# A four-stage decoder block: attention scores computed a second time by key, with their operands laid out through DRAM

## The chip, the cores and the metric

One core of one Trainium2 chip runs the whole program. The time is that of the device in microseconds, from launch to end; the median of three runs is given with the lowest and the highest. One execution was taken with the hardware profiler, and all rows below come from it.

## What is computed

Input is x of 16 batches of 128 tokens and 256 features, all float32. Four attention blocks, each followed by a normalisation, are chained with two mixtures of experts:

```
x1 = norm(x  + causal_attention(x))                # CAUSAL
x1 = norm(x1 + experts chosen by itok, of ctx)     # experts0
x2 = norm(x1 + gated, scaled attention(x1))        # SCALED
x3 = norm(x2 + routed experts(x2))                 # routing, slots
x4 = norm(x3 + attention with rotary q, k(x3))     # ROTARY
x5 = norm(x4 + attention to ctx(x4))               # CROSS
out = norm(x5 + shared and routed experts(x5))     # experts1
```

An attention has 16 heads of 16 features: for each head softmax(q k^T / 4) v, with keys after the query masked in CAUSAL, then a projection by a 256 x 256 matrix, the residual and the normalisation. Scores must be more exact than one pass with operands rounded to fp32r gives. So each q and k is split into a high part (rounded to fp32r) and a low part (the rest).

## The kernel before, in words

All four attentions are made by one function, `attention(stage, kept, prefetch)`, which writes one instruction stream for each engine, all with explicit semaphores. There is no scheduler: the order on an engine is the order in which `step(p, a, c, l)` is written, and a step works on four batches at once: p (projection of q, k, v), a (scores), c (weighted values) and l (residual and normalisation, one batch later each). `attention_steps` calls it NB + 3 = 19 times.

What a batch passes through:

- p: x is loaded (`load`, L375), transposed on TensorE, multiplied by wqkv (L477, or L473 and L474 in CROSS; v at L492 or L489). VectorE writes qk. ScalarE makes the high parts (L592, L593), VectorE the low part of k (L675), GpSimd the low part of q (L749).
- a: TensorE transposes four tiles each of kparts, qhigh and qlow (L422, the line of all transposes). ScalarE and VectorE lay the transposed k on the diagonal of kdiag (L413), so that one product of 128 x 512 gives the scores of four heads, queries in partitions. `scores` makes two such products for each of four groups, with qhT (L522) and qlT (L523), ahead of them the mask in CAUSAL (L521). VectorE takes the row maximum (L707), ScalarE the exponentials, 16 of 128 x 128, each with its maximum as bias (L549).
- c: the probabilities are transposed to have the keys in partitions, sixteen transposes (`probs_to_keys`), copied by VectorE (L703), and multiplied with v (`weighted_values`, L538).
- l: the output is transposed back (oT, L597), divided by its sum (L690, L695), transposed (attT, L561), projected (`product`, L509), added to xb (L714, xb by GpSimd at L746), and normalised (L718 to L734; the root by GpSimd at L754).

SyncE only loads x and ctx four batches ahead, prefetches weights for the next stages (L387) and stores the result (L381). GpSimd also fills the buffer routed_dram (L771) and splits a bias in CAUSAL.

Of the kernel before, what the change touches and what calls it, by code (L numbers as in the profile page):

```python
# [25 lines left out]
F32 = mybir.dt.float32  # L26
# [8 lines left out]
P = 128  # L35
NB = 16
# [22 lines left out]
class At:  # L59


    def __init__(self, stage, b):
        self.b, self.n, self.half, self.p, self.q = b, b + NB * stage, b // 2, b % 2, b % 4


def at(stage, b):
    return At(stage, b) if 0 <= b < NB else None


# [5 lines left out]


def attention_steps(eng, stage, step):

    for b in range(NB + 3):
        step(*(at(stage, b - back) for back in range(4)))  # L80


def program(nc, t, out):
    ctx = ExitStack()
    with ctx:
# [13 lines left out]
        routed = dram("routed_dram", [SLOTS * P, ROW])  # L99
        bias_parts = dram("bias_parts_dram", [E, 2, HID + D])  # L100
# [8 lines left out]
        QKB, VB, OTB, TB = bank[0], bank[1], bank[2], bank[3]  # L109
        SB = [bank[4], bank[5]]  # L110
        PTB = [bank[6], bank[7]]
# [4 lines left out]
        maskq = sb("maskq", [P, HG, P], BF16)  # L116
        minus_half = sb("minus_half", [P, NB])
        cosb = sb("cosb", [P, DK // 2])
        sinb = sb("sinb", [P, 2, DK // 2])

        v = [sb(f"v_{i}", [P, H, HP]) for i in range(2)]
        wqkv = sb("wqkv", [P, 4, KT, 3 * D])
        wo = sb("wo", [P, 4, KT, D])
        gatew = sb("gatew", [P, KT, D])
        bqkv = sb("bqkv", [P, 2, 3 * D])
        bout = sb("bout", [P, 4, D])
        scalew = sb("scalew", [P, D])
        gateb = sb("gateb", [P, D])
        n1g = sb("n1g", [P, D])
        n1b = sb("n1b", [P, D])  # L130
# [3 lines left out]
        wlog = sb("wlog", [P, KT, E])  # L134
        blog = sb("blog", [P, E])
        n2g = sb("n2g", [P, D])
        n2b = sb("n2b", [P, D])
        ones = sb("ones", [P, P])
        lower = sb("lower", [P, P])
        ascend = sb("ascend", [P, E])  # L140
        descend = sb("descend", [P, E])
        iotas = sb("iotas", [P, E, NB])
        slotn = sb("slotn", [P, SLOTS, E])
        keepmask = sb("keepmask", [P, E, NB])
        pair = sb("pair", [2, P], F32R)


# [5 lines left out]
        qkv_made = sem("qkv_made")  # L153
        qkT_made = sem("qkT_made")
        s_made = sem("s_made")
        probsT_made = sem("probsT_made")
        av_made = sem("av_made")
        o_made = sem("o_made")
        attT_made = sem("attT_made")
        proj_made = sem("proj_made")  # L160
        xT_kept = sem("xT_kept")
        probs_kept = sem("probs_kept")
        high_kept = sem("high_kept")
        qT_kept = sem("qT_kept")
        kT_kept = [sem(f"kT_kept_{i}") for i in range(2)]
        oT_kept = sem("oT_kept")
        attT_kept = sem("attT_kept")
        qk_kept = sem("qk_kept")
        klow_kept = sem("klow_kept")
        qlow_kept = sem("qlow_kept")  # L170
        v_kept = sem("v_kept")
        max_kept = sem("max_kept")
        probsT_kept = sem("probsT_kept")
        rden_done = sem("rden_done")
        att_kept = sem("att_kept")
        res_done = sem("res_done")
        ln_step = sem("ln_step")
        ln_done = sem("ln_done")
        xb_done = sem("xb_done")
        rstd_done = sem("rstd_done")  # L180
        kdiag_cleared = sem("kdiag_cleared")
        passed = sem("passed")

# [45 lines left out]
        x2_copied = sem("x2_copied")  # L229
        row_meta = sem("row_meta")  # L230
# [46 lines left out]
        maskf = start.enter_context(nc.sbuf_tensor("maskf", [P, P], F32))  # L277
        consts = [(ident[:], t["ident"]), (maskf[:], t["maskq"]), (wqkv[:, CAUSAL], t["wqkv"][:, CAUSAL]), (wo[:, CAUSAL], t["wo"][:, CAUSAL])]
# [11 lines left out]
        with nc.Block() as block:  # L290
# [8 lines left out]
            @block.vector  # L299
            def _(dve):  # L300

                dve.wait_ge(loaded, LOADED)
                dve.tensor_copy(identb[:], ident[:])
                dve.tensor_copy(maskq[:], maskf[:].unsqueeze(1).broadcast_to([P, HG, P]))

            @block.gpsimd
            def _(pool):
# [3 lines left out]
                for i in range(2):  # L311
                    pool.memset(v[i][:], 0.0).then_inc(init, 1)
                pool.wait_ge(init, 5)
                for i in range(2):
                    pool.memset(v[i][:, :, DK:DK + 1], 1.0).then_inc(init, 1)
                pool.wait_ge(init, 7)
# [7 lines left out]

        def attention(stage, kept, prefetch):
# [5 lines left out]

            x = [sb(f"x_{i}", [P, D]) for i in range(2)]
            cx = [sb(f"cx_{i}", [P, P]) for i in range(2)]
            xb = [sb(f"xb_{i}", [P, D]) for i in range(4)]
            xT = sb("xT", [P, KT + 1, P])

            qk = sb("qk", [P, 2, H, DK])
            kparts, qhigh, qlow = (sb(n, [P, H, 2, DK], F32R) for n in ("kparts", "qhigh", "qlow"))  # L340
            qhT, qlT = (sb(n, [P, NG, P], F32R) for n in ("qhT", "qlT"))
            kdiag = sb("kdiag", [P, NG, HG, P], F32R)
            negmax = sb("negmax", [P, NG, HG])
            probs = [sb(f"probs_{g}", [P, HG, P]) for g in range(NG)]
            probsT = [sb(f"probsT_{i}", [P, HG, P]) for i in range(2)]
# [4 lines left out]
            y = sb("y", [P, D])  # L350
# [18 lines left out]
            def attention_sp(sp, stage):  # L369
# [13 lines left out]
                for b in range(4):  # L383
                    if stage in X_IN:
                        load(at(stage, b))
# [1405 lines left out]
```

## Time and profile before

| | |
|---|---|
| median of 3 runs | 1698.25 us (1696.06 to 1698.65) |
| the profiled execution | 1690.62 us, span of its instructions 1688.8 us |
| TensorE busy | 1491.5 us (88%), mean granted clock 0.950 |
| VectorE, ScalarE, GpSimd busy | 1196.0, 788.0, 423.9 us |
| moved by DMA | 65.81 MB, mean 39 GB/s |
| CAUSAL, experts0 | to 222.5, to 597 us |
| SCALED, routing and slots | to 831.5, to 1053 us |
| ROTARY, CROSS, experts1 | to 1274.5, to 1474, to 1689 us |

The profiled execution's own time is 7.6 us below the median. Busy time of an engine is the time in which at least one of its instructions ran. PEclk is the TensorE clock that was granted, as a share of 2.4 GHz. The DMA share is the mean busy share of the core's 16 DMA engines.

### The profile page before, as it was taken

To read this page: it belongs to the slowest core of one execution; us is meant where nothing else is said; L and a number is where in the kernel's file an instruction comes from. 1 tells how busy PE (TensorE), PEld (TensorE's weight loads), DVE (VectorE), ACT (ScalarE), POOL (GpSimd) and SP (SyncE) were. 2 spreads that over 40 slices of the span, in tenths; PEclk is the share of its full clock that TensorE was granted. 3 is DMA by queue.
4 is the path that set the end of the run, shared out by engine and by line. 5 is a ranking of instruction groups with operands and counts; after the bars stand their busy time and mean duration, and the time that the engine had idled before them with its cause. 6 is when DMAs were issued, how large, how long until landed. Compare 5 with 4: busy or idle time off the path is not lost. (4 is left out here: it accounts for less than half of the span.)

```text
span 1688.8 us, 30010 instructions
## 1 busy us (share of the span) xinstructions
PE 1491.5 (88%) x9760; PEld 1119.3 (66%) x9761; DVE 1196.0 (71%) x2551; ACT 788.0 (47%) x2075; POOL 423.9 (25%) x523
## 2 busy tenths in 40 slices
PE   6999989999999979999627886799996999779997
PEld 4666678998998946666424453466664677568886
DVE  4888864555455668888324776699995999767777
ACT  4677732122112157777303342567665777523332
POOL 2222131111010012233234776121111222260000
PEclk9999989999999989999758998899998999989999
DMA  5330010000010040000122120000003000000000
GB/s 174 121 117 15 1 51 26 25 12 26 11 37 0 0 199 11 11 10 10 63 96 56 57 67 26 17 20 26 20 17 123 20 20 16 1 1 1 13 14 25
DMA packets 37252, 65.81 MB, mean 39 GB/s; under 512 B 8068, under 2 KB 26501, under 8 KB 36364
## 3 DMA queue, kind: packets, MB, share of 16 engines
q1 hardware_dynamic: 33164, 51.82, 9.3%
q0 software_dynamic: 3968, 12.48, 2.0%
q8 instruction: 64, 1.05, 0.3%
q14 instruction: 56, 0.46, 0.1%
HBM read 45.54 MB, written 19.66 MB: 39 GB/s over the span
## 5 line engine op out<-in xcount | busy, mean ns | idle before, releaser
L549 ACT ACTIVATE probs<-bank,negmax 128x128 f32<-128x128 f32 x1024 | 288.3, 385 | 74.4 <-DVE negmax L707 74.2
L749 POOL TENSOR_TENSOR qlow<-qk,qhigh 128x512 fp32r<-128x512 f32 x64 | 82.1, 1282 | 533.4 <-ACT qhigh L593 533.4
L939 ACT ACTIVATE hid_high<-bank 128x512 fp32r<-128x512 f32 x128 | 76.6, 598 | 273.8 <-PE bank L894 273.8
L969 DVE SCALAR_TENSOR_TENSOR hid_low<-bank,hid_high 128x512 fp32r<-128x512 f32 x128 | 87.6, 689 | 140.2 <-ACT hid_high L939 137.6
L707 DVE TENSOR_REDUCE negmax<-bank 128x4 f32<-128x512 f32 x256 | 171.3, 683 | 16.5 <-PE bank L523 16.4
L703 DVE COPY probsT<-bank 128x512 f32<-128x512 f32 x256 | 169.7, 686 | 14.3 <-PE bank L422 12.5
L422 PE MATMUL bank<-ident,probs 128*128 128x128 f32 x1024 | 150.3, 280 | 0.0
L908 PE MATMUL bank<-wb_high,hid_high 128*128 128x256 f32 x512 | 144.4, 282 | 0.0
L910 PE MATMUL bank<-wb_high,hid_low 128*128 128x256 f32 x512 | 144.3, 282 | 0.0
L909 PE MATMUL bank<-wb_low,hid_high 128*128 128x256 f32 x512 | 144.1, 281 | 0.0
L522 PE MATMUL bank<-kdiag,qhT 128*128 128x512 f32 x256 | 129.9, 508 | 2.4 <-ACT probs L549 2.1
L422 PEld LDWEIGHTS bank<-ident,probs 128*128 128x128 f32 x1024 | 111.5, 141 | 25.4 <-issue 23.2
L538 PEld LDWEIGHTS bank<-probsT,v 128*32 128x32 f32 x2048 | 43.1, 108 | 90.0 <-issue 56.8
L538 PE MATMUL bank<-probsT,v 128*32 128x128 f32 x2048 | 99.3, 283 | 3.2 <-DVE probsT L703 1.2
L892 PE MATMUL bank<-xT_high,wa_high 128*128 128x512 f32 x256 | 101.3, 396 | 0.0
L523 PE MATMUL bank<-kdiag,qlT 128*128 128x512 f32 x256 | 101.1, 395 | 0.0
L893 PE MATMUL bank<-xT_low,wa_high 128*128 128x512 f32 x256 | 101.1, 395 | 0.0
L894 PE MATMUL bank<-xT_high,wa_low 128*128 128x512 f32 x256 | 101.0, 395 | 0.0
L477 PE MATMUL bank<-wqkv,xT 128*128 128x512 f32 x192 | 95.8, 624 | 4.3 <-ACT xT L573 4.3
L909 PEld LDWEIGHTS bank<-wb_low,hid_high 128*128 128x128 f32 x512 | 96.5, 189 | 1.3
L908 PEld LDWEIGHTS bank<-wb_high,hid_high 128*128 128x128 f32 x512 | 96.4, 188 | 1.3
L910 PEld LDWEIGHTS bank<-wb_high,hid_low 128*128 128x128 f32 x512 | 96.5, 188 | 0.0
(272 smaller groups left out, 3452.9 us busy)
## 6 DMA issues: line engine op xcount, KB each, us to landing
routed_dram<-fill POOLq DMA_DIRECT2D x1, 5934.0 KB, 21.0
t_row<-routed_dram SPq DMA_DIRECT2D x23, 258.0 KB
w_raw<-in_wa SPq DMA_DIRECT2D x8, 512.0 KB, 3.2
w_raw<-in_wb SPq DMA_DIRECT2D x8, 512.0 KB, 3.2
wa<-in_wa SPq DMA_DIRECT2D x1, 4096.0 KB, 12.2
wb<-in_wb SPq DMA_DIRECT2D x1, 4096.0 KB, 22.0
x<-x_dram SPq DMA_DIRECT2D x32, 128.0 KB, 2.1
wqkv<-in_wqkv SPq DMA_DIRECT2D x1, 2304.0 KB, 9.3
```

The costliest lines, as they stand in the source:

```text
L422: ins = pe.transpose(dst[:, k * P:(k + 1) * P], src_of(k), ident[:])
L522: pe.matmul(s[:], qhT[:, g, :], kdiag[:, g], start=stage != CAUSAL, stop=False)
L523: pe.matmul(s[:], qlT[:, g, :], kdiag[:, g], start=False, stop=True).then_inc(s_made, 1)
L538: ins = pe.matmul(OTB[HP * r:HP * (r + 1), g * P:(g + 1) * P], v[c.p][:, HG * g + r, :], probsT[g % 2][:, r, :], start=True, stop=True, sk ...
L549: ins = act.activation(probs[g][:, r, :], SB[g % 2][:, r * P:(r + 1) * P], ACT.Exp, bias=negmax[:, g, r:r + 1])
L703: dve.tensor_copy(probsT[g % 2][:].rearrange("p r q -> p (r q)"), PTB[g % 2][:]).then_inc(probsT_kept, 1)
L707: dve.tensor_reduce(negmax[:, g, :], SB[g % 2][:].rearrange("p (r k) -> p r k", r=HG), AX.X, ALU.max, negate=True).then_inc(max_kept, 1)
L892: pe.matmul(z[:], wah[u][:, k, w], xTh[:, k, cols(g)], start=k == 0, stop=False)
L893: pe.matmul(z[:], wah[u][:, k, w], xTl[:, k, cols(g)], start=False, stop=False)
L908: pe.matmul(o, hidh[i % 2][:, c, w], wbh[u][:, c, :], start=c == 0, stop=False)
L909: pe.matmul(o, hidh[i % 2][:, c, w], wbl[u][:, c, :], start=False, stop=False)
L910: ins = pe.matmul(o, hidl[i % 2][:, c, w], wbh[u][:, c, :], start=False, stop=c == HC - 1)
```

## The change

The probabilities are no longer transposed. Instead the scores are made a second time with the keys in partitions, so that the exponentials come out as the next product wants them. The maxima, found on the scores by query, enter this second product as two more rows of its operands (the high and the low part of the negated maximum against rows of ones), so no bias is needed and an exponential takes 512 columns at once.

Both products use the same layout, with 128 rows j, s, d, q: two halves j, four slots s (high x high, low q with high k, high q with low k, and the units and maxima), 16 features d. To get from the transposed q and k (rows d, q and heads in columns) to this layout, a batch goes through DRAM: ScalarE and VectorE write the three tiles qkh, qlkh and qhkl, SyncE writes each by one DMA into `parts` (three DRAM buffers, taken in turn), and reads the rows of k and of q back in the next step. GpSimd copies the halves of these rows onto the diagonals kdi and qdi. VectorE's and ScalarE's split maxima are transposed by TensorE and put into qdi by four small DMAs which ScalarE issues. Prefetches are now issued by ScalarE too, two a step.

A batch now spans seven steps (p, h, r, a, c, l, m) of NB + 6 = 22. The host reorders the columns of wqkv and what belongs to them. Besides, the fill of routed_dram moves from CAUSAL to experts0, and the load of wb from the prefetches of SCALED to `routing`; v has five buffers in place of two. `m_put` and the other new semaphores are waited on as shown.

```diff
+        parts = [dram(f"parts_dram_{i}", [2, 4, DK, 4, 2 * D]) for i in range(3)]
...
+            qkh, qlkh, qhkl = ([sb(f"{n}_{i}", [P, 2 * D], F32R) for i in range(2)] for n in ("qk_high", "q_low_k_high", "q_high_k_low"))
+            qpl = [sb(f"q_plain_{i}", [P, 4, D], F32R) for i in range(2)]
+            kpl = [sb(f"k_plain_{i}", [P, 4, D], F32R) for i in range(3)]
+            qdi, kdi = ([sb(f"{n}_diag_{i}", [P, 2, 4, D], F32R) for i in range(2)] for n in ("q", "k"))
...
+            def plain_rows(i, which):
+
+                return parts[i].rearrange("j s d q n -> (j s d) q n")[:, :, which * D:(which + 1) * D]
...
+                def put_parts(a):
+
+                    if a.b >= 3:
+                        before = Bt(stage, a.b - 3)
+                        sp.wait_ge(q_in[before.p], 16 * (before.u + 1))
+                        sp.wait_ge(k_in[before.p3], 16 * (before.u3 + 1))
+                    for slot, tile in enumerate((qkh, qlkh, qhkl)):
+                        if slot == 0:
+                            sp.wait_ge(hi_kept, a.n + 1)
+                        if slot == 1:
+                            sp.wait_ge(lo_kept, 2 * a.n + 2)
+                            sp.wait_ge(dup_kept, 2 * a.n + 2)
+                        sp.dma_start(parts[a.p3][:, slot].rearrange("j d q n -> j (d q) n"), tile[a.p][:].bitcast(F32)).then_inc(parts_out[a.p3], 16)
+
+                def plain(a):
+
+                    sp.wait_ge(parts_out[a.p3], 48 * (a.u3 + 1))
+                    if a.b >= 3:
+                        sp.wait_ge(kd_made, 2 * a.n - 4)
+                        sp.wait_ge(st_made, 4 * a.n - 8)
+                    sp.dma_start(kpl[a.p3][:].bitcast(F32), plain_rows(a.p3, 1)).then_inc(k_in[a.p3], 16)
+                    if a.b >= 2:
+                        sp.wait_ge(s_made, 4 * a.n - 4)
+                        sp.wait_ge(qd_made, 2 * a.n - 2)
+                    sp.dma_start(qpl[a.p][:].bitcast(F32), plain_rows(a.p3, 0)).then_inc(q_in[a.p], 16)
...
+                for s in range(STEPS):
+                    h, r, m = at(s - 1), at(s - 2), at(s - 6)
+                    if r:
+                        plain(r)
+                    if s >= 1 and at(s + 1) and stage in X_IN:
+                        load(at(s + 1))
+                    if h:
+                        put_parts(h)
+                    if m and stage in X_OUT:
+                        store(m)
...
+                def pair_products(to, g, plain, diag, mask, inc):
+                    beta, up = g // 2, g % 2
+                    for v_ in range(2):
+                        q = 2 * up + v_
+                        n = slice(beta * P, (beta + 1) * P)
+                        o = to[:, v_ * D:(v_ + 1) * D]
+                        if stage == CAUSAL:
+                            pe.matmul(o, identb[:], mask[:, 0:2, :], start=True, stop=False)
+                        ins = pe.matmul(o, plain[:, q, n], diag[:, :, q, n], start=stage != CAUSAL, stop=True)
+                    ins.then_inc(inc, 1)
...
+                def scores_by_key(c, g):
+                    if g == 0:
+                        pe.wait_ge(k_in[c.p3], 16 * (c.u3 + 1))
+                        pe.wait_ge(qd_made, 2 * c.n + 2)
+                        pe.wait_ge(m_put[c.p], 64 * (c.u + 1))
+                    wait(pe, pT_kept, 4 * c.n + g - 1)
+                    pair_products(PT[g % 2], g, kpl[c.p3], qdi[c.p], maskk, st_made)
...
+                def numerators(c, g):
+                    act.wait_ge(st_made, 4 * c.n + g + 1)
+                    wait(act, av_made, 4 * c.n + g - 3)
+                    act.activation(pT[g][:].rearrange("p r q -> p (r q)"), PT[g % 2][:], ACT.Exp, scale=float(DK) ** -0.5).then_inc(pT_kept, 1)
...
+                        act.copy(qkh[h.p][:], QK[:]).then_inc(hi_kept, 1)
+                        act.wait_ge(hi_kept, h.n + 1)
+                        high = qkh[h.p][:].bitcast(F32)
+                        act.copy(qlkh[h.p][:, D:2 * D], high[:, D:2 * D]).then_inc(dup_kept, 1)
+                        act.copy(qhkl[h.p][:, 0:D], high[:, 0:D]).then_inc(dup_kept, 1)
...
+                        for j in range(2):
+                            for k, m in enumerate((mTh, mTl)):
+                                row = 64 * j + 48 + k
+                                act.dma_start(qdi[a.p][row:row + 1, j].rearrange("a q (b n) -> a (q b) n", b=2).bitcast(F32),
+                                              m[a.p][8 * j:8 * j + 8].bitcast(F32)).then_inc(m_put[a.p], 16)
...
+                        pool.tensor_copy(kdi[r.p][0:64, 0], kpl[r.p3][0:64].bitcast(F32)).then_inc(kd_made, 1)
...
+                        pool.tensor_copy(kdi[r.p][64:128, 1], kpl[r.p3][64:128].bitcast(F32)).then_inc(kd_made, 1)
...
+                        pool.tensor_copy(qdi[r.p][0:64, 0], qpl[r.p][0:64].bitcast(F32)).then_inc(qd_made, 1)
...
+                        pool.tensor_copy(qdi[r.p][64:128, 1], qpl[r.p][64:128].bitcast(F32)).then_inc(qd_made, 1)
```

SyncE's queue in the steady steps of ROTARY, before: x is what a step loads, xo what it stores.

```order
L375 DMA x_2<-x_dram 128x256 [waits xb_done,xT_made]
L381 DMA x_dram<-xo_2 128x256 [waits ln_done]
L375 DMA x_2<-x_dram 128x256 [waits xb_done,xT_made]
L381 DMA x_dram<-xo_2 128x256 [waits ln_done]
L375 DMA x_2<-x_dram 128x256 [waits xb_done,xT_made]
```

The same place with the change; parts_out is raised by the landing of the writes to parts_dram.

```order
L419 DMA k_plain_2<-parts_dram 128x4x256 [waits st_made,kd_made,parts_out_0]
L423 DMA q_plain_2<-parts_dram 128x4x256 [waits qd_made,s_made]
L391 DMA x_2<-x_dram 128x256 [waits xb_done,xT_made]
L411 DMA parts_dram<-qk_high_2 2x64x512 [waits hi_kept,k_in_1,q_in_1]
L411 DMA parts_dram<-q_low_k_high_2 2x64x512 [waits dup_kept,lo_kept]
L411 DMA parts_dram<-q_high_k_low_2 2x64x512
```

Five DMAs a batch are new, and the reads of a batch stand, behind a wait for its writes, ahead of the next batch's writes.

TensorE at the head of a steady step of CROSS before, from the transposes of the outputs oT to the projection (wo).

```order
L422 MATMUL bank<-ident,oT 128x128 [waits res_done,oT_kept]
L422 MATMUL bank<-ident,oT 128x128 x3
L422 MATMUL bank<-ident,kparts 128x128 [waits klow_kept]
L422 MATMUL bank<-ident,kparts 128x128 x3
L422 MATMUL bank<-ident,qhigh 128x128 [waits high_kept,v_kept]
L422 MATMUL bank<-ident,qhigh 128x128 x3
L422 MATMUL bank<-ident,att 128x128 [waits att_kept]
L422 MATMUL bank<-ident,att 128x128
L422 MATMUL bank<-ident,qlow 128x128 [waits oT_kept,qlow_kept]
L422 MATMUL bank<-ident,qlow 128x128 x3
L422 MATMUL bank<-ident,probs_3 128x128 [waits probsT_kept,probs_kept]
L422 MATMUL bank<-ident,probs_3 128x128 x3
```

The same place with the change; raw holds q and k of batch h.

```order
L466 MATMUL bank<-ident,oT 128x128 [waits res_done,oT_kept]
L466 MATMUL bank<-ident,oT 128x128 x3
L525 MATMUL bank<-ident,cx_3 128x128 [waits v_kept,x_loaded_1]
L466 MATMUL bank<-ident,x_3 128x128 x2
L483 MATMUL bank<-k_diag_3,q_plain_3 128x256 [waits max_kept,q_in_0,kd_made]
L483 MATMUL bank<-k_diag_3,q_plain_3 128x256
L466 MATMUL bank<-ident,raw 128x128 [waits raw_kept]
L466 MATMUL bank<-ident,raw 128x128 x3
L483 MATMUL bank<-k_diag_3,q_plain_3 128x256 [waits max_kept,mTl_kept,mTh_kept]
L483 MATMUL bank<-k_diag_3,q_plain_3 128x256
L466 MATMUL bank<-ident,att 128x128 [waits att_kept]
L466 MATMUL bank<-ident,att 128x128
```

The transposes of probs and eight of twelve of q and k parts are gone, scores are halved in width and stand in more places, and they wait for kd_made, which GpSimd raises after the read of k_plain.

## Rows read from the trace of the kernel before

**Rows 1.** The page: busy us, share of the span and instructions by engine.
```profile
PE 1491.5 (88%) x9760; PEld 1119.3 (66%) x9761; DVE 1196.0 (71%) x2551; ACT 788.0 (47%) x2075; POOL 423.9 (25%) x523
```
**Rows 2.** The four stages of attention: length, PE, PEld, DVE, ACT, POOL busy, PEclk, DMA share, GB/s.
```profile
8.70:222.50 213.80, 201.33 (x1472) 135.23 (x1472) 171.07 (x321) 138.06 (x401) 49.19 (x56) 0.99 0.23 77
597.00:831.50 234.50, 209.25 (x1504) 143.41 (x1504) 189.87 (x402) 155.25 (x464) 63.92 (x80) 0.96 0.12 45
1053.00:1274.50 221.50, 197.33 (x1408) 125.95 (x1408) 188.00 (x352) 142.36 (x417) 42.52 (x48) 0.96 0.06 20
1275.00:1474.00 199.00, 178.27 (x1424) 129.37 (x1424) 170.52 (x321) 138.32 (x400) 42.56 (x48) 0.96 0.11 38
```
**Rows 3.** VectorE in order of time, CROSS: first and last of nine residual additions.
```profile
1330.67 0.41 DVE L714 TENSOR_TENSOR y<-bank,xb 128x256 f32<-128x256 f32 x1
...
1420.73 0.42 DVE L714 TENSOR_TENSOR y<-bank,xb 128x256 f32<-128x256 f32 x1
```
**Rows 4.** TensorE in order of time, one steady step of CROSS (start us, us).
```profile
1364.23 0.48 PE L522 MATMUL bank<-kdiag,qhT 128*128 128x512 f32 x1
1364.55 0.39 PE L523 MATMUL bank<-kdiag,qlT 128*128 128x512 f32 x1
1364.78 0.40 PE L522 MATMUL bank<-kdiag,qhT 128*128 128x512 f32 x1
1365.02 0.39 PE L523 MATMUL bank<-kdiag,qlT 128*128 128x512 f32 x1
1365.34 0.43 PE L538 MATMUL bank<-probsT,v 128*32 128x128 f32 x8
...
1371.26 0.60 PE L422 MATMUL bank<-ident,kparts 128*128 128x128 f32 x4
1371.69 0.60 PE L422 MATMUL bank<-ident,qhigh 128*128 128x128 f32 x4
...
1373.46 1.04 PE L422 MATMUL bank<-ident,probs 128*128 128x128 f32 x8
1374.34 1.03 PE L509 MATMUL bank<-wo,attT 128*128 128x256 f32 x4
```
**Rows 5.** TensorE in experts0: two of many products of 256 columns in fp32r.
```profile
300.14 0.28 PE L910 MATMUL bank<-wb_high,hid_low 128*128 128x256 f32 x1
300.26 0.28 PE L908 MATMUL bank<-wb_high,hid_high 128*128 128x256 f32 x1
```
**Rows 6.** ScalarE in order of time, the same step: copies of 512 and 256 columns.
```profile
1370.13 0.59 ACT L597 COPY oT<-bank 128x512 f32<-128x512 f32 x1 [0.63 <-PE bank L538]
...
1373.23 0.37 ACT L561 COPY attT<-bank 128x256 f32<-128x256 f32 x1 [0.16 <-PE bank L422]
```
**Rows 7.** GpSimd in order of time: the same copy of 1,024 elements.
```profile
231.28 1.04 POOL L866 CAST wb_high<-w_raw 128x1024 fp32r<-128x1024 f32 x1 [3.66 <-DMA w_raw<-in_wb]
```
**Rows 8.** DMA issues: KB each, median us from issue to landing.
```profile
w_raw<-in_wa SPq DMA_DIRECT2D x8, 512.0 KB, 3.2
x<-x_dram SPq DMA_DIRECT2D x32, 128.0 KB, 2.1
```
**Rows 9.** Stretch in which wa and wb are loaded.
```profile
600.00:615.00 15.00, 12.42 (x38) 6.84 (x38) 6.84 (x16) 6.92 (x20) 1.96 (x2) 0.80 0.99 424
```
**Rows 10.** Stretch inside the fill of routed_dram, which writes rows of 2 KB to DRAM.
```profile
80.00:96.00 16.00, 16.00 (x119) 10.93 (x118) 14.78 (x30) 10.79 (x35) 2.70 (x3) 1.00 1.02 379
```
**Rows 11.** VectorE in order of time: the first qk of CAUSAL.
```profile
17.14 0.69 DVE L643 TENSOR_TENSOR qk<-bank,bqkv 128x512 f32<-128x512 f32 x1 [6.18 <-PE bank L477]
```
**Rows 12.** Stretch at the end of CAUSAL, from the last steady step.
```profile
198.00:222.50 24.50, 18.80 (x152) 12.14 (x150) 16.26 (x38) 10.86 (x34) 1.78 (x4) 0.88 0.00 1
```
**Rows 13.** DMA issues of prefetched weights.
```profile
wa<-in_wa SPq DMA_DIRECT2D x1, 4096.0 KB, 12.2
...
w7g<-in_w7g SPq DMA_DIRECT2D x1, 1280.0 KB, 5.9
```
**Rows 14.** Stretch right behind CAUSAL.
```profile
224.00:227.00 3.00, 3.00 (x16) 3.00 (x15) 2.22 (x4) 2.08 (x4) 2.92 (x2) 0.50 0.00 0
```

More of the change, by code:

```diff
@@ new lines, in attention_sp @@
+                if stage in X_IN:
+                    load(at(0))
+                    load(at(1))
+                if stage == CAUSAL:
+                    sp.wait_ge(unit_set, 2)
+                    for i in range(3):
+                        for j in range(2):
+                            sp.dma_start(parts[i][j, 3], unit[:].unsqueeze(1).broadcast_to([DK, 4, 2 * D])).then_inc(unit_put, 16)
+                    sp.wait_ge(unit_put, 96)
+                for s in range(STEPS):
[8 more added lines that the diff above has]
+                        store(m)
@@ new lines, in attention_pe @@
+                for s in range(STEPS):
+                    p, h, a, c, l = (at(s - k) for k in (0, 1, 3, 4, 5))
+                    if l:
+                        pe.wait_ge(oT_kept, l.n + 1)
+                        wait(pe, res_done, l.n)
+                        transposes(TB, lambda k: oT[:, k, :], NG, o_made)
+                    if p:
+                        if stage in X_IN:
+                            pe.wait_ge(x_loaded[p.p], x_count(p))
+                        wait(pe, v_kept, p.n)
+                        if stage == CROSS:
+                            pe.transpose(XV[:, KT * P:(KT + 1) * P], cx[p.p][:], ident[:])
+                        transposes(XV, lambda k: x_in(p)[:, k * P:(k + 1) * P], KT, xT_made)
+                    if a:
+                        scores(a, 0)
+                    if h:
+                        pe.wait_ge(raw_kept, h.n + 1)
+                        transposes(QK, lambda k: raw[:, k * P:(k + 1) * P], 4, parts_made)
+                    if a:
+                        scores(a, 1)
@@ L678, in step @@
-                    if p and (stage == CAUSAL or stage == CROSS):
-                        dve.wait_ge(qkv_made, 2 * p.n + 2)
-                        wait(dve, av_made, 4 * p.n - 4)
-                        bias = bqkv[:, 0 if stage == CAUSAL else 1, 2 * D:3 * D].rearrange("p (h d) -> p h d", h=H)
-                        dve.tensor_tensor(v[p.p][:, :, 0:DK], VB[:, 0:D].rearrange("p (h d) -> p h d", h=H), bias, ALU.add).then_inc(v_kept, 1)
-                    if a:
-                        row_max(a, 3)
@@ L774, in attention_pool @@
+                    if p and stage == ROTARY:
+                        pool.wait_ge(rope_step, 3 * p.b + 3)
+                        wait(pool, parts_made, p.n)
+                        pool.tensor_tensor(raw[:], tmpa[:], tmpb[:], ALU.add).then_inc(raw_kept, 1)
+                    if stage == CAUSAL and s == NB // 2:
                         pool.wait_ge(bias_loaded, 16)
                         pool.tensor_copy(biash[:], bias[:]).then_inc(bias_split, 1)
-                    if stage == CAUSAL and b == 9:
```

760 lines of the change are left out of this document (383 added, 377 removed).

## The prediction

> **What bounds the kernel now.** I read the busy time by engine first, then the four attention stages as stretches, then one steady step of TensorE in order of time, and last the DMA rows. TensorE is busy 88% of the span and VectorE 71% [rows 1]. The four stages of attention take 213.8, 234.5, 221.5 and 199.0 us, together 868.8 [rows 2]; in them TensorE is busy 89 to 94%, VectorE 80 to 86%, GpSimd about a fifth, and the DMA engines 6 to 23%. So attention is a TensorE kernel with VectorE close behind, and DMA is nearly free. The length of a step is the distance of two residual additions: eight steps of the last stage take 1420.73 - 1330.67 = 90.06 us, 11.3 each [rows 3]. Everything outside attention is untouched but for two moved loads: 1690.62 us of the profiled execution less 868.8 is 821.8.
>
> **What the change moves off the engines.** The 16 transposes of the probabilities go; eight of them take 1374.34 - 1373.46 = 0.88 us, so 1.76 a batch [rows 4]. Of the twelve transposes of q and k parts four are left; four take 1371.69 - 1371.26 = 0.43 us, so 0.87 goes. Scores take eight products of 512 columns at a pitch of 0.23 us (1365.02 - 1364.78), and each visit to them among the other products costs 0.09 us on entry (0.32 in place of 0.23) and 0.09 on leaving: 8 x 0.23 + 3 x 0.18 = 2.4 us. After it there are sixteen products of 256 columns, at 0.118 us [rows 5], in seven visits: 1.9 + 1.3 = 3.2 us. The transpose of the maxima adds 0.1. TensorE thus saves 1.76 + 0.87 - 0.8 - 0.1 = 1.7 us a batch; in CAUSAL the mask goes from four products of 512 columns to sixteen of 256, another 0.12 x 16 - 0.23 x 4 = 1.0, and 0.8 is left. VectorE loses four copies of 512 columns and its half of the kdiag casts; ScalarE has 4 exponentials of 512 columns for 16 of 128, and gets the row copies and four small DMA issues. GpSimd gets four copies of 1,024 elements, 1.04 us each by the same copy of w_raw [rows 7]: with its other work some 6 us of a step, not a bound. So by the engines alone it would be 16 x (3 x 1.7 + 0.8) = 94 us faster.
>
> **What it adds: a trip through DRAM.** Each batch's q and k parts are written by three DMAs of 256 KB and read back by two of 512 KB. Nothing in the trace of before has this path, so its price is built from three rows. Fixed part: 128 KB land in 2.1 us and 512 KB in 3.2 [rows 8]; with 26.5 GB/s for each of 16 DMA engines (424 GB/s at a share of 0.99, [rows 9]) their bytes take 0.3 and 1.2 us, which leaves 1.8 and 2.0; I take 1.9. Writing rows of 2 KB to DRAM: 379 GB/s while the fill of routed_dram runs, all 16 engines full [rows 10], so 23.7 GB/s for one engine.
>
> The open price is how many of the 16 engines a write uses. The bounds are far apart. If all 16, the three writes (786 KB) take 2.1 us. If two, each write puts 131 KB on an engine, 131,072 / 23.7 = 5.5 us, and all three stand on the same two: 16.6 us. I take two. A transfer has to be cut between the engines along a dimension that both its sides have. Every transfer of the rows that fills the engines, the loads of wa, w_raw and x and the fill, has 128 partitions outermost on one side and 128 rows or more on the other. The new write has 128 partitions on one side, but on the other two halves, a gap, then 64 rows: order prints 2x64x512 for it where it prints 128x for all others. The outermost sizes 128 and 2 have only a cut in two in common. No row of before has such a transfer at a size that would tell, so this is a reading of the pattern, and its chance is below.
>
> The Trainium skill states this rule (DMA: Bandwidth & Descriptors, section "Why a DMA increments its semaphore by 16 and not by 1"): the number of engines is the largest up to 16 that divides the slowest dimension of both patterns, which here is two. No run here shows it yet. By it the sum is the one that follows; by its contrary it is one of the two rivals with sixteen engines. The same page gives some 27 GiB/s for an engine, with which the three writes would be an estimated 13.6 us.
>
> **The cycle.** SyncE's queue is in order. In step s it waits until batch s-2's three writes have landed, issues its two reads, then a load of x, and only then the writes of batch s-1. On the two engines that write, these follow each other: fixed 1.9, a sixteenth of the reads (1,048,576 / 16 / 26.5 = 2.5), x 0.3, the writes 16.6. That is 21.3 us for a batch. Two or three buffers make no difference, since the queue lets one batch's writes out at a time. The rest hides in it: a step of TensorE, with its waits, is 10 to 12 us and starts when batch s-3's rows, read 1.9 + 2.5 us into the cycle, have been spread by GpSimd.
>
> A stage is then: to the first parts 11.0 us (qk is there at 17.83, [rows 11], the stage began at 8.70, [rows 2]; 0.43 for transposes, 0.6 and 2 x 0.37 for the split, [rows 6]); the first write 18.5; fifteen cycles 319.5; the last reads 4.4; two copies of GpSimd 2.1; and from scores to the end as now, 24.5 [rows 12]. Together 380.0 us, four times 1520. The prefetched weights share the two engines: wa is 4,096 KB and three of 1,280 KB follow in CROSS [rows 13], 9.9 and 9.3 us at 26.5 GB/s an engine, and the first stage has about twice that of wa: 37 us in all. The moved fill (some 20 us, beside the 374 us of experts0) and wb's load (4 MB, 10 us, beside routing, of which nothing but the expert products wants it) cost nothing: if that cover were gone, 10 and 20 us. Sum: 1520 + 37 + 822 = 2379 us, against the profiled execution's 1690.6. The median of the runs is 1698.25, 7.6 above; the forecast is **2385 us**.
>
> Its own range: writes at 26.5 GB/s give 14.8 and a cycle of 19.5, stage 351, total 2264; if the fixed part is covered as well, 17.6 and 2142. From the two landing rows alone (384 KB more in 1.1 us, 22.3 GB/s an engine) the cycle is 22.7 and the total 2468. TensorE will idle half of each step. Right behind the barrier after CAUSAL, in which it idled, it works at a granted clock of 0.50, which is 1.2 GHz [rows 14]. At that level its 9 us of work are 18, and with 3 to 6 us of waits a step could pass 21; 24 us for a step would add 4 x 16 x 2.7 = 173 us to 2379. So 2140 to 2600.
>
> **Rivals.** (1) *Sixteen engines write, and TensorE's saving comes through: faster.* A write of a batch takes 1.9 + 2.1, its read 4.4, so DMA fits well within a step of 10. The saving of 94 us stands, against a longer pipeline: per stage some 9 us before the first scores (4.0 + 4.4 + 2.1 less the copies they replace) and 4 us for the extra last step, 52 in all. 1690.6 - 94 + 52 = 1649. It decides if each write is cut into 16. (2) *Sixteen engines write, and new waits take the saving.* The transposes of the outputs now stand first in a step, right behind the last weighted values, and wait for ScalarE's copy (0.59, [rows 6], and some 0.15 of signal). Before, the copy ran beside scores. And between the transposes of q and k and the projection ScalarE has 0.6 + 2 x 0.37 for the split, 0.6 for an exponential and 0.37 for attT, 2.3 us, where TensorE has 1.2 us of work. 64 x (0.75 + 1.1) = 118: 1649 + 118 = 1767. Between the two lies a result that can't be told from no change. (3) *The change does not do what it says*, that is TensorE's instructions stay as they are: order excludes it, as the transposes of probs are gone.
>
> For two engines speaks the built pattern; against it that no row shows a transfer so confined. For sixteen speaks that all large transfers of before spread fully, but all have 128 outermost.
>
> **Chances.** Two engines: 0.82. Sixteen with new waits: 0.08. Sixteen and faster: 0.08. In between, within 0.2%: 0.02. 0.2% is about what a measurement of this kernel can tell from no change. The first two are slower: 0.90; faster 0.08; same 0.02. The range must hold nearly all of the first case, so I go a little beyond its bounds, to 2000 and 2620; the rivals near 1650 and 1767 are left out with their 0.18.
>
> **What would show it.** In the profile after: steady steps of about 21 us in all four stages, alike although their engine work differs; reads of k_plain waiting on the last write, for some 17 us; the DMA share in steady steps low, (2 x 19 + 14 x 2.8) / (16 x 21.3) = 0.23, at 1.8 MB / 21.3 us = 86 GB/s; TensorE, VectorE and ScalarE idle about half of it until kd_made. Wrong it would be if a write of 256 KB lands in about 3 us, if the steps are 10 to 12 us long, or if TensorE waits for something other than the rows read back. If the cycle is right and the clock decides, steps would be longer than 23 us at a clock near 0.5.

## The result, and the profile after

The changed kernel takes 2467.23 us (median of four runs, 2461.7 to 2472.07), the kernel before 1697.84 in the same session: a ratio of 1.4533, with a 95% interval of 1.4495 to 1.457. It is slower by 769 us. The forecast was 2385 us, with a range of 2000 to 2620.

The busy line of the page, after, to set beside [rows 1]:

```profile
PE 1560.6 (63%) x8992; PEld 1177.1 (48%) x8993; DVE 985.5 (40%) x2276; ACT 565.4 (23%) x1197; POOL 622.6 (25%) x739
```

VectorE and ScalarE have 210 and 223 us less to do, GpSimd 199 more, and TensorE runs 768 instructions fewer. Yet it is busy longer, by 69 us. The four attention stages as stretches tell why (same columns as [rows 2]):

```profile
9.98:425.00 415.02, 219.23 (x1433) 150.58 (x1434) 121.80 (x263) 83.61 (x180) 92.14 (x104) 0.74 0.30 98
799.70:1210.00 410.30, 229.42 (x1263) 153.69 (x1262) 143.07 (x324) 100.53 (x256) 109.98 (x129) 0.72 0.26 88
1432.40:1838.60 406.20, 216.13 (x1168) 144.28 (x1168) 124.66 (x276) 86.09 (x193) 106.04 (x112) 0.66 0.25 84
1838.60:2247.00 408.40, 191.61 (x1191) 143.92 (x1192) 117.97 (x260) 81.25 (x177) 87.99 (x100) 0.65 0.26 90
```

Fewer instructions are busy longer, at a mean granted clock of 0.65 to 0.74 where it was 0.96 to 0.99, between the two levels of 1.2 and 2.4 GHz, in stretches in which TensorE is busy only half the time. The product with wo, the same 256 instructions before and after, shows it alone: a mean of 522 ns after and 395 before. The stages take 415, 410, 406 and 408 us, all alike, though before they spread from 199 to 234.5. Four stages so different in their engine work come out alike where something common to them all sets the pace, and not one of their engines. Their sum is 1640 us, 771 more than the 868.8 of before, of a loss of 773.5 between the two profiled executions. The rest of the profiled execution, 2464.1 - 1639.9 = 824.2, is what it was (821.8).

SyncE's queue in order of time, one steady step of CAUSAL (start us, us of issue, line, transfer):

```profile
112.81 0.56 SPq L419 DMA_DIRECT2D k_plain<-parts_dram  x1
113.46 0.58 SPq L423 DMA_DIRECT2D q_plain<-parts_dram  x1
114.14 0.56 SPq L391 DMA_DIRECT2D x<-in_x  x1
114.80 0.54 SPq L411 DMA_DIRECT2D parts_dram<-qk_high  x1
115.43 2.02 SPq L411 DMA_DIRECT2D parts_dram<-q_low_k_high  x1
117.51 4.29 SPq L411 DMA_DIRECT2D parts_dram<-q_high_k_low  x1
135.20 0.56 SPq L419 DMA_DIRECT2D k_plain<-parts_dram  x1
```

The last row is the first of the next step, 22.4 us after the first. Behind the write of q_high_k_low, whose issue ends at 121.80, SyncE stands for 13.4 us until the writes have landed. The third write needs 4.29 us only to be issued, against 0.54 for the first, which fits a path that is full. How much of the DMA engines they use can be read from a stretch of the same step (columns as in [rows 2]), while the writes run alone:

```profile
121.00:134.00 13.00, 11.84 (x86) 8.43 (x86) 7.27 (x16) 5.07 (x11) 2.68 (x3) 0.87 0.13 51
```

A share of 0.13 is two of sixteen engines (2 / 16 = 0.125), and it stands still for 13 us: the three writes have two engines. These move 51 GB/s, 25.5 each, near the 26.5 of an engine that is full [rows 9], so the share is not many engines each a little busy. The load of x stands in SyncE's queue behind the reads that wait. TensorE in order of time, in the same step, with its idle time and what ended it in brackets:

```profile
120.29 0.69 PE L466 MATMUL bank<-ident,x 128*128 128x128 f32 x2 [9.57 <-DMA x<-in_x]
```

The page's groups of instructions, first row, after (busy us, mean ns | idle before them, and what ended most of it), and three of its rows on DMA (KB each, median us to landing):

```profile
L816 POOL CAST k_diag<-k_plain 64x1024 fp32r<-64x1024 f32 x64 | 65.9, 1030 | 1062.1 <-DMA k_plain<-parts_dram 938.8
...
k_plain<-parts_dram SPq DMA_DIRECT2D x64, 512.0 KB, 3.8
q_plain<-parts_dram SPq DMA_DIRECT2D x64, 512.0 KB, 6.3
parts_dram<-qk_high SPq DMA_DIRECT2D x64, 256.0 KB
```

GpSimd waits 939 us for k_plain, 57 times, while the read itself lands 3.8 us after its issue. So the wait is for the issue, which stands behind the writes of the batch.

### The profile page after: what moved, and what is told of

It is laid out like the page before. It is cut to its first block and busy times, and to the rows that moved or that the text cites. A ratio compares the mean times of both kernels' runs of the same rounds, so it can differ in the third digit from the quotient of the medians.

```text
span 2462.3 us, 28053 instructions
## 1 busy us (share of the span) xinstructions
PE 1560.6 (63%) x8992; PEld 1177.1 (48%) x8993; DVE 985.5 (40%) x2276; ACT 565.4 (23%) x1197; POOL 622.6 (25%) x739
## 5 line engine op out<-in xcount | busy, mean ns | idle before, releaser
L816 POOL CAST k_diag<-k_plain 64x1024 fp32r<-64x1024 f32 x64 | 65.9, 1030 | 1062.1 <-DMA k_plain<-parts_dram 938.8
L483 PE MATMUL bank<-k_diag,q_plain 128*128 128x256 f32 x512 | 197.8, 478 | 183.8 <-POOL k_diag L825 134.5
L590 ACT ACTIVATE probsT<-bank 128x512 f32<-128x512 f32 x256 | 153.5, 601 | 388.8 <-PE bank L483 388.4
L483 PEld LDWEIGHTS bank<-k_diag,q_plain 128*128 128x128 f32 x512 | 134.7, 299 | 213.3 <-POOL k_diag L825 154.9
L466 PE MATMUL bank<-ident,x 128*128 128x128 f32 x96 | 30.6, 419 | 258.7 <-DMA x<-in_x 145.9
L483 PE MATMUL bank<-q_diag,k_plain 128*128 128x256 f32 x512 | 159.7, 418 | 3.6 <-DMA q_diag<-max_low 3.6
L599 ACT COPY xT<-bank 128x256 f32<-128x256 f32 (+1 forms) x64 | 25.6, 399 | 541.1 <-PE bank L466 481.0
L483 PEld LDWEIGHTS bank<-q_diag,k_plain 128*128 128x128 f32 x512 | 111.8, 261 | 33.8 <-issue 32.5
L558 PE MATMUL bank<-wqkv,xT 128*128 128x512 f32 x192 | 117.2, 743 | 10.7 <-DVE q_high_k_low L747 9.3
L472 PE MATMUL bank<-wo,attT 128*128 128x256 f32 x256 | 98.5, 522 | 22.9 <-ACT attT L614 20.7
```

The costliest lines, as they stand in the source:

```text
L472: ins = pe.matmul(TR, attT[:, k, :], w[:, k, :], start=k == 0, stop=k == KT - 1)
L483: ins = pe.matmul(o, plain[:, q, n], diag[:, :, q, n], start=stage != CAUSAL, stop=True)
L558: ins = pe.matmul(QK[:], xT[:, k, :], wqkv[:, stage, k, 0:2 * D], start=k == 0, stop=k == KT - 1)
L590: act.activation(pT[g][:].rearrange("p r q -> p (r q)"), PT[g % 2][:], ACT.Exp, scale=float(DK) ** -0.5).then_inc(pT_kept, 1)
```

## The experiments

The steady step is the mean of ten distances between residual additions, from a stage's third to its thirteenth; the fill is the time from the first clearing of the diagonals to the stage's first residual addition. All in us, in the order CAUSAL, SCALED, ROTARY, CROSS:

| kernel | time | steady steps | fill |
|---|---|---|---|
| before | 1698 | 12.1, 13.2, 12.5, 11.3 | 33, 40, 36, 30 |
| changed | 2467 | 23.1, 21.8, 22.1, 22.4 | 94, 101, 92, 94 |
| each write in halves | 1931 | 15.2, 14.2, 15.2, 15.4 | 57, 64, 62, 56 |
| and the maxima by SyncE | 1859 | 13.9, 13.4, 13.4, 12.0 | 56, 66, 59, 62 |
| and reordered | 1813 | 12.4, 13.3, 14.8, 10.4 | 53, 65, 52, 54 |
| and an addition of ROTARY on VectorE | 1764 | 12.1, 13.5, 11.4, 10.2 | 55, 64, 48, 54 |

**Each write in two halves.** The same bytes from the same tiles into the same places by the same queue, but each write of a batch is two DMAs of 64 rows:

```diff
-sp.dma_start(parts[a.p3][:, slot].rearrange("j d q n -> j (d q) n"), tile[a.p][:].bitcast(F32)).then_inc(parts_out[a.p3], 16)
+for j in range(2):
+    sp.dma_start(parts[a.p3][j, slot].rearrange("d q n -> (d q) n"), tile[a.p][64 * j:64 * j + 64, :].bitcast(F32)).then_inc(parts_out[a.p3], 16)
```

> Each write of 2 x 64 rows becomes two writes of 64 rows: same bytes, same DRAM addresses, same rows of 2 KB, six DMAs a batch in place of three. Theory A (a DMA is cut by its outermost dimension, so two engines carried each write): a batch's writes land in about 1.9 + 2.1 = 4 us in place of 18.5, steps of some 10 to 12 us, total between 1650 and 1770 us. Theory B (the path through DRAM is slow as such, by its rows or its addresses): steps stay above 20 us, total 2400 to 2500.

1931.49 us (median of six, 1912.26 to 1941.03): 1.1362 times before, interval 1.1321 to 1.1403. 536 us of the 770 are gone. SyncE's queue, a steady step of CAUSAL:

```profile
121.95 1.12 SPq L412 DMA_DIRECT2D parts_dram<-qk_high  x2
123.16 1.23 SPq L412 DMA_DIRECT2D parts_dram<-q_low_k_high  x2
124.45 1.23 SPq L412 DMA_DIRECT2D parts_dram<-q_high_k_low  x2
129.27 0.57 SPq L420 DMA_DIRECT2D k_plain<-parts_dram  x1
```

A stretch of the same step in which the writes run alone:

```profile
125.00:127.00 2.00, 2.00 (x17) 1.18 (x16) 1.63 (x3) 0.00 (x0) 0.45 (x1) 1.00 0.85 197
```

The reads start 3.6 us after the last write's issue in place of 13.4. The DMA share while they are written is 0.85 in place of 0.13. Twice as many DMAs move the same bytes in about a third of the time (7.3 us from the first issue to the read, for 20.4): neither the bytes, nor their number, nor DRAM, nor the queue was the price, but the shape of one transfer. The step, though, is 14 to 15 us and not the 10 to 12 that were expected, and the total is 160 us above the expected range. ScalarE and TensorE in order of time, one step of CROSS:

```profile
1594.33 0.59 ACT L647 COPY oT<-bank 128x512 f32<-128x512 f32 x1 [0.35 <-PE bank L511]
1594.39 0.63 ACTq L654 DMA_DIRECT2D q_diag<-max_high  x1
1595.05 0.63 ACTq L654 DMA_DIRECT2D q_diag<-max_low  x1
1595.70 0.63 ACTq L654 DMA_DIRECT2D q_diag<-max_high  x1
1596.36 0.63 ACTq L654 DMA_DIRECT2D q_diag<-max_low  x1
1597.09 0.48 ACT L600 COPY xT<-bank 128x384 f32<-128x384 f32 x1 [2.17 <-POOL q_diag L841]
...
1596.71 0.38 PE L467 MATMUL bank<-ident,att 128*128 128x128 f32 x2
1600.94 0.71 PE L484 MATMUL bank<-q_diag,k_plain 128*128 128x256 f32 x4 [3.85 <-DMA q_diag<-max_low]
```

Four DMAs of 4 KB each take 2.6 us of ScalarE's order, so that xT is copied late, and the last lands by 1600.9, some 4 us after the end of its issue. TensorE stands for it, over the whole run 73.1 us in 39 waits; in the changed kernel this wait came to 3.6 us, as the two-engine writes had covered it.

**Only the third write in halves.** A dose between the two.

> Only the third write of a batch is split in two of 64 rows, the other two stay 2 x 64. Theory A: 5.5 us of the 16.6 on the two engines go, 64 x 5.5 = 350 us less, about 2115 us, steps of 16 to 17 us. Theory B: about 2467 us. A third, that the slow thing is a lone bad write or the wait of SyncE at the third issue (4 to 5 us there): the gain would be all of that wait or nothing.

One run, 2171.61 us, steps of 18.7, 16.9, 17.5 and 17.1. Undoing one write of three gives 296 us, 4.6 a batch, where 350 us were expected. 262,144 bytes are 5.1 us at 51 GB/s and 1.3 at the 197 GB/s of the stretch above: 3.8 less, and the other 0.8 is not accounted for. The other two together give only 240 us more, 3.8 a batch: below some 17 us a step something else holds it.

**Writes ahead of reads.** SyncE issues the writes of batch h before the reads of batch r in a step.

```diff
-if r:
-    plain(r)
 if s >= 1 and at(s + 1) and stage in X_IN:
     load(at(s + 1))
 if h:
     put_parts(h)
+if r:
+    plain(r)
```

> SyncE issues a batch's writes ahead of the reads of the batch before, so it no longer waits for the landing of one batch's writes before it issues the next. Theory A with my cycle (fixed 1.9 us in the cycle, since the queue lets one batch out at a time): up to 1.9 us less a step, up to 120 us, 2350 to 2467. If the fixed part was covered already: 2467. If the reads now stand behind 16.6 us of writes on the two engines and that is late for the scores: slower than 2467.

One run, 2673.08 us: worse, the last of the three outcomes named, with steps of 24.3 to 27.7. The page's DMA rows, and a stretch of ROTARY in which the writes have ended and a batch's reads have not:

```profile
k_plain<-parts_dram SPq DMA_DIRECT2D x64, 512.0 KB, 14.9
q_plain<-parts_dram SPq DMA_DIRECT2D x64, 512.0 KB, 11.3
...
1712.00:1715.00 3.00, 0.00 (x0) 0.00 (x0) 0.00 (x0) 0.00 (x0) 1.25 (x2) 0.50 0.14 48
```

A read of 512 KB that landed in 3.8 us takes 14.9 when the writes are queued ahead of it. Some 4.7 us of it is the read's issue (1698.91 to 1703.64 in that step). The rest fits a read that is done when its slowest part is: for the last 3 us the reads run at a share of 0.14, on two engines, while the others have finished. That these two are those which the writes had filled is not shown, but nothing else there confines a read to two. The order in the changed kernel was the better one.

**Two DRAM buffers.** The prediction said that two or three make no difference. The writes of a batch now wait for the reads of the batch two before it.

```diff
-if a.b >= 3:
-    before = Bt(stage, a.b - 3)
+if a.b >= 2:
+    before = Bt(stage, a.b - 2)
...
-parts[a.p3][:, slot]
+parts[a.p][:, slot]
```

> The changed kernel with two DRAM buffers in place of three: the writes of a batch wait for the reads of the batch two before it. The prediction said that two or three make no difference, since SyncE's queue lets one batch's writes out at a time. Theory: the reads of batch b-2 were issued a step earlier and land in some 4 to 6 us, long before; total within 0.5% of the changed kernel (2455 to 2480), steady steps 22.4. Rival (three buffers let a read and a write overlap): 64 x 2 to 4 us more, 2590 to 2720.

One run, 2433.82 us, 1.4% under the changed kernel; steps of 20.9 to 23.1. The rival (a third buffer lets reads and writes overlap) is out. That it is faster than the 2455 to 2480 expected rests on a single run and stays unexplained.

**The buffer laid out slot first.** Here the written side becomes 128 rows in one piece, and the read side gets the gap: four slots of 64 rows.

```diff
-parts = [dram(f"parts_dram_{i}", [2, 4, DK, 4, 2 * D]) for i in range(3)]
+parts = [dram(f"parts_dram_{i}", [4, 2, DK, 4, 2 * D]) for i in range(3)]
...
-return parts[i].rearrange("j s d q n -> (j s d) q n")[:, :, which * D:(which + 1) * D]
+return parts[i].rearrange("s j d q n -> j s (d q) n")[:, :, :, which * D:(which + 1) * D]
...
-sp.dma_start(kpl[a.p3][:].bitcast(F32), plain_rows(a.p3, 1)).then_inc(k_in[a.p3], 16)
+for j in range(2):
+    sp.dma_start(kpl[a.p3][64 * j:64 * j + 64].bitcast(F32), plain_rows(a.p3, 1)[j]).then_inc(k_in[a.p3], 16)
```

> The changed kernel with the DRAM buffer laid out slot first: each write then is one DMA of 128 rows of 2 KB (prints 128x512), and each read is two DMAs of 64 rows whose source is 4 slots x 64 x 256. Theory (a transfer is cut along what the outermost dimensions of both sides have in common): writes go to sixteen engines, 2.1 us for three, and the four reads (4 against 64: a cut in four) to four, 4 x 65,536 bytes on each at 24 to 26.5 GB/s, 10 to 11 us. The cycle is then 1.9 + 10.5 + 2.1 + 0.3 and the 1.1 by which the changed kernel's was longer: 14.8 to 16 us a step, between the 22.4 of the changed kernel and what sixteen engines give; and the maxima's four DMAs, which may stand behind the reads, can add to it. Total 1980 to 2150. Rival 1 (only the written side or only a gap within 128 rows matters, reads spread fully): reads land in 4 to 5 us, steps of 14 to 15 us by the maxima's trip or less, total 1860 to 1940. Rival 2 (any transfer with a gap in its rows is confined to two): reads 20 us a batch, step 25, total about 2600.

One run, 2113.86 us, steps of 16.6, 16.1, 16.8 and 17.3. SyncE's queue, one step of CROSS:

```profile
1752.08 4.46 SPq L425 DMA_DIRECT2D q_plain<-parts_dram  x2
1756.63 2.64 SPq L391 DMA_DIRECT2D x<-x_dram  x1
1759.33 0.43 SPq L393 DMA_DIRECT2D cx<-in_ctx  x1
1759.85 0.70 SPq L411 DMA_DIRECT2D parts_dram<-qk_high  x1
1760.64 0.56 SPq L411 DMA_DIRECT2D parts_dram<-q_low_k_high  x1
1761.26 0.64 SPq L411 DMA_DIRECT2D parts_dram<-q_high_k_low  x1
1768.09 1.11 SPq L420 DMA_DIRECT2D k_plain<-parts_dram  x2
```

A stretch of CAUSAL in the same run, in which the reads run:

```profile
216.00:220.00 4.00, 3.54 (x26) 2.38 (x26) 1.44 (x3) 1.36 (x3) 0.00 (x0) 1.00 0.27 93
```

The writes are issued in 0.56 to 0.70 us each now, and the slow issue has moved to the reads (4.46 for two) and to the load behind them. The page gives 3.0 us to landing for the write of qk_high. The share of 0.27 is near four of sixteen engines. So the confinement follows the gap, whichever side it is on, and a cut in four costs less than a cut in two. The total lies in the expected range, the steps are up to 1.3 us above theirs, and rival 1 (reads spread fully, 1860 to 1940) and rival 2 (about 2600) are out.

**Without the DMAs of the maxima.** The first experiment's kernel, less the four DMAs of ScalarE and the waits for them. It leaves out the maxima: the exponentials are taken without them.

```diff
-pe.wait_ge(m_put[c.p], 64 * (c.u + 1))
...
-act.dma_start(qdi[a.p][row:row + 1, j].rearrange("a q (b n) -> a (q b) n", b=2).bitcast(F32),
-              m[a.p][8 * j:8 * j + 8].bitcast(F32)).then_inc(m_put[a.p], 16)
```

> As e1_halves, but the four small DMAs of a batch that put the maxima into q_diag are left out, with the waits for them; the exponentials then are taken without a maximum subtracted. Theory C (in e1_halves the step is set by the maxima's way: four issues of 0.63 us on ScalarE, then a landing some 4 us after the last issue, for which TensorE waits 3.9 us): ScalarE is free 2.5 us earlier and TensorE's wait goes, steps of 11 to 12 us in place of 15.3, total 1932 - 64 x 3.5 to 4.2 = 1665 to 1710 us. Theory D (the step is set by the reads of 1 MB or by the six writes): steps stay at 14 to 16 us, total above 1850.

One run, 1768.96 us: 163 us less than with them, 2.5 us a batch, more than either of the waits below. Issue and landing went together here; this run does not part them. But it did not reach 1710. The waits by engine show what is left (us in total, times, longest):

```profile
PE bank L473 <- ACT attT L614: 46.5, 64, 1.2
PE bank L467 <- ACT oT L646: 45.2, 64, 0.7
```

These two are the waits of the prediction's second rival, which priced attT at 70 and oT at 48 us; they come in every one of the 64 batches.

**The maxima by SyncE, then a new order.** First SyncE issues the four small DMAs, at the head of its next step, in place of ScalarE:

```diff
+h, r, c, m = at(s - 1), at(s - 2), at(s - 4), at(s - 6)
+if c:
+    put_maxima(c)
```

> As e1_halves, but SyncE issues the maxima's four DMAs, at the head of its next step and so ahead of the reads of 1 MB, in place of ScalarE. Theory C, with the landing late because it queues behind the reads: landing falls to about 2 us after the last issue, ScalarE is free 2.5 us earlier, steps of 12.5 to 13.5 us, total 1750 to 1840. If the landing's wait is a fixed cost of a DMA with one row of destination: 1850 to 1932. Theory D: 1932 or a little more, as the reads start 2.5 us later.

1858.84 us (1856.63 to 1861.14), ratio 1.0979 (1.0954 to 1.1004): 73 us less, but above the 1750 to 1840 expected if the landing were late only for the reads ahead of it, and inside the range given for a landing that costs the same wherever it is issued. TensorE still waits for it, 47.5 us in 23 waits. On top of that TensorE transposes x ahead of oT, and makes the third scores by query, the projection and q and k before the first scores by key; ScalarE copies attT ahead of its first exponential.

```diff
-if l:
-    pe.wait_ge(oT_kept, l.n + 1)
-    wait(pe, res_done, l.n)
-    transposes(TB, lambda k: oT[:, k, :], NG, o_made)
...
+if l:
+    pe.wait_ge(oT_kept, l.n + 1)
+    wait(pe, res_done, l.n)
+    transposes(TB, lambda k: oT[:, k, :], NG, o_made)
...
-if c:
-    scores_by_key(c, 0)
-    scores_by_key(c, 1)
...
+    scores_by_key(c, 0)
+    scores_by_key(c, 1)
+    weighted_values(c, 0)
```

> As e5_max_by_sp, with TensorE's step reordered: x ahead of the transposes of the outputs, and the third scores by query, the product with wo and the projection of q and k ahead of the first two scores by key; ScalarE copies attT ahead of the first exponential. It covers the waits for the maxima, for oT and for attT by work. Theory C and rival 2 of the prediction (oT 0.75 us, attT 1.1 us a batch exposed): 1.5 to 3 us a step below e5, total 1600 to 1720, perhaps below the kernel before. If VectorE's and ScalarE's chains decide instead: within 30 us of e5.

1813.12 us (1811.57 to 1814.29), ratio 1.0707 (1.0683 to 1.073): 46 us less, but above the range expected. TensorE's wait for the maxima is down to 8.7 us. CROSS now steps in 10.4 us, under the 11.3 of [rows 3], but ROTARY went from 13.4 to 14.8. GpSimd in order of time, one step of ROTARY:

```profile
1257.40 1.03 POOL L842 CAST q_diag<-q_plain 64x1024 fp32r<-64x1024 f32 x1
1258.49 1.04 POOL L845 CAST q_diag<-q_plain 64x1024 fp32r<-64x1024 f32 x1
1259.61 1.26 POOL L850 TENSOR_TENSOR raw<-tmpa,tmpb 128x512 f32<-128x512 f32 x1
```

The addition that makes raw, which the next batch's transposes need, stands behind two copies of the diagonals.

**That addition on VectorE.**

```diff
-pool.tensor_tensor(raw[:], tmpa[:], tmpb[:], ALU.add).then_inc(raw_kept, 1)
...
+dve.wait_ge(rope_step, 3 * p.b + 3)
+wait(dve, parts_made, p.n)
+dve.tensor_tensor(raw[:], tmpa[:], tmpb[:], ALU.add).then_inc(raw_kept, 1)
```

> The reordered kernel of the run before this one, with the addition that makes raw in ROTARY on VectorE, directly behind the three rotary products, in place of GpSimd behind the copies onto q_diag. Theory: ROTARY's steady step of 14.8 us is set by raw, which stands on GpSimd behind two copies of 1.03 us that wait for the read of q_plain; with it gone ROTARY falls to the 13.3 us of SCALED or a little below, 16 x 1.5 = 24 us and something in the first steps: 1813 becomes 1780 to 1792, the other three stages stay within 0.3 us a step. Rival: ROTARY is set by VectorE's own work or by the trip of the maxima, and the addition only adds 0.7 us to VectorE: 1810 to 1825.

1764.09 us (1752.45 to 1772.17), ratio 1.0391 (1.0342 to 1.0439). ROTARY falls from 14.8 to 11.4 us, over twice what was expected, and the total is below the expected 1780. The steady steps are now 11.8 us on average against 12.3 before, and the kernel is still 4% slower. VectorE in CROSS, the first clearing, the first and the last residual addition:

```profile
1339.52 1.76 DVE L732 MEMSET k_diag<- 128x2048 f32 x1 [2.71 <-PEq L861]
...
1393.18 0.42 DVE L709 TENSOR_TENSOR y<-bank,xb 128x256 f32<-128x256 f32 x1 [0.25 <-PE bank L486]
...
1548.23 0.42 DVE L709 TENSOR_TENSOR y<-bank,xb 128x256 f32<-128x256 f32 x1 [2.12 <-PE bank L486]
```

From first to last addition this stage takes 155.1 us, against 163.6 before (1308.11 to 1471.74). But the first comes 53.7 us after the clearing, against 30.4. Over the four stages the fifteen intervals sum to 700 us against 709, a gain of 9, and the fills to 221 against 140, a loss of 81: together 72, of the 81.5 between the two profiled executions (1772.17 and 1690.62); 69.5 is the difference of the medians. So what is left of the loss is mostly in the fill, and not in the steady step. The three more clearings of diagonals are not what lengthens it: in CAUSAL the first addition of raw comes 8.1 us after the first clearing (18.45 and 10.35), and qk before came 8.0 after it (17.14 and 9.19). What lies between that and the first residual addition is the batch's longer way; no run shortened it by itself.

## Why the prediction was right, and where it was off

**The bound and the untouched part.** Outside attention 821.8 us were forecast and 824.2 measured. The moved fill and the load of wb cost nothing that can be seen.

**Two engines.** This was the step on which the forecast hung, and the trace bears it out: a DMA share of 0.13 while the writes run alone, 0.85 with each write in halves of 64 rows, and 0.27 for the reads of the slot-first layout, at steps of 22.4, 15 and 16.6 us. The rule of the Trainium skill (DMA: Bandwidth & Descriptors, section "Why a DMA increments its semaphore by 16 and not by 1") gives two, sixteen and four for the three shapes, and the trace agrees: 0.13 is two of sixteen, 0.27 is near four, and 0.85 is at least fourteen. The Trainium skill also has some 27 GiB/s for an engine (the same page, section "Specifications"), by which three writes would be an estimated 13.6 us; measured are 25.5 GB/s for each of the two, and 15.4 us.

**The cycle, with two terms off in opposite directions.** From the issue of one read of k_plain to the next, the sixty cycles of the four stages take 1358 us, 22.6 each, where the sum has 21.3. The writes were priced too high, at the 23.7 GB/s an engine of the fill [rows 10]: 16.6 us for the 15.4 measured. What stands around them was priced too low, 4.7 us for 7.2 (22.6 - 15.4). A part of that is in the reads, here alone in a stretch of CROSS after:

```profile
1986.00:1989.00 3.00, 0.00 (x0) 0.00 (x0) 0.00 (x0) 0.00 (x0) 0.47 (x1) 0.50 0.93 297
```

They were priced at 424 GB/s, from loads with larger rows [rows 9], 2.5 us for a megabyte on sixteen engines, and run at 297 GB/s with the engines as full: 3.5 us. Their rows are of 1 KB, which would be a reason; no run varied it. The same two errors meet in the first batch: 18.4 us from its first write to its first read (20.68 to 39.12) for 18.5 forecast, but 15.4 and 3.0 for 16.6 and 1.9. That the forecast of this term was so close is in part luck.

**Where the 85 us between the sum and the profiled execution (2379 and 2464.1) lie.** The sixty cycles took 80 us more than their 1278, of which the forecast had 37 apart, as prefetched weights. From the last read's issue to the end of a stage it took 162 us for 124 in the four stages, 38 us more; it was priced as the end of the pipeline before [rows 12], which has fewer steps. The start of the stages gives 2 us and the rest of the kernel 2. Two small sums of the prediction are off as well: the way to the first parts adds up to 10.9 us and not 11.0, and the prefetches to 39 and not 37, if the first stage has twice wa's 9.9.

**Alike stages, and clock.** 406 to 415 us in all stages: right. In stretches of steady steps the DMA share was 0.26 to 0.29 at 88 to 98 GB/s, for 0.23 and 86 forecast; the 86 left out the load of x, with which it is 92. The granted clock fell to 0.65, but did not reach the 0.50 of [rows 14] over a stage, and it did not set the pace: in CROSS TensorE was busy 191.6 of 408.4 us at that clock.

**The rivals.** Both rivals with sixteen engines, at 1649 and 1767 us, were too low. With writes in halves the kernel takes 1931 us, and without the maxima's DMAs 1769. The second rival listed the waits for oT and attT, which are there (45 and 47 us of TensorE's idle time), and missed the largest: four small DMAs that ScalarE has to issue, and a landing of about 4 us, 163 us in all. The first rival's saving of 94 us was never seen: the intervals between residual additions gave 9 us in the last kernel, and 17 in the one without the maxima. Its fill of 13 us a stage came to 20. And the writes of a batch on sixteen engines, priced at 2.1 us, are 4.0 at the 197 GB/s measured.

What stays open is why SCALED, at 13.5 us, is the one stage that never fell below its 13.2 of before, and why two buffers gave 2434 in place of 2467.

## What to carry to other kernels

Look at the outermost size of both sides of every DMA that moves much: print the patterns, and where one begins with a small number (2x64x512), cut the transfer by hand along it, or lay the buffer out so that its rows are in one piece. Before moving work off a busy engine through DRAM, price three things in rows: the landing, the engine time of issuing small DMAs, and the steps by which the pipeline grows, since these are paid in each stage's fill. A cover that hides one wait hides others too: take away the largest cost and look again before pricing the rest.

## What the runs showed of the hardware

- How many of the 16 DMA engines a transfer has shows in the DMA share of a stretch in which it runs alone: 0.13 and 51 GB/s for writes of 2x64x512, 0.27 and 93 GB/s for reads of four slots of 64 rows, 0.85 and 197 GB/s for writes of 64 rows.
- Issuing a DMA takes the issuing engine's time: 0.63 us each for DMAs of 4 KB by ScalarE, 0.54 us for the first write of a batch, and 4.29 for the third in the step shown (2.1 to 8.4 over the run), when two engines have the first two to carry.
- A transfer waits for its slowest part: a read of 512 KB takes 14.9 us instead of 3.8 when two engines have writes ahead of it, 4.7 of them its issue, and its last 3 us run at the share of two engines.
- TensorE's own work gets longer when it idles half the time: at a mean granted clock of 0.65 to 0.74, the same 256 products with wo took 522 ns each instead of 395. Here that did not set the time.
